# Token columns laid out batch by batch: eight whole and two rest attention tiles in place of twelve

## The chip, the cores and the metric

One core of one Trainium2 chip runs the whole program. The metric is the device time of one execution in microseconds (us). The kernel before takes 328.11 us, the median of three runs (327.42 to 329.26).

Engines are named as in the profile: PE (TensorE, the matrix engine), PEld (its weight loads), DVE (VectorE), ACT (ScalarE), POOL (GpSimd), SP (SyncE, which issues most transfers). PSUM is the memory that PE writes; its eight banks hold 512 fp32 columns for each of 128 partitions.

## The reference

```python
# 8 batches, 64 image tokens and 77 text tokens each (N = 141), C = 256, 16 heads of 16
h = patches(x) @ Wp.T + b + pos              # 64 tokens of 16*16*3 pixels
h = concat([h, txt], axis=1)                 # 8 x 141 x 256
def attn(x):                                 # on layernorm(h)
    q = softplus(gelu(x @ q_w1.T + q_b1) @ q_w2.T + q_b2)
    k = softplus(gelu(x @ k_w1.T + k_b1) @ k_w2.T + k_b2)
    v, g = gelu(x @ v_w.T + v_b), gelu(x @ g_w.T + g_b)
    z = 1 / (einsum('bhcn,bhc->bhn', q, k.sum(-1)) * SCALE + dim)
    A = einsum('bhcn,bhcm->bhnm', q, k)
    out = (einsum('bhnm,bhdm->bhdn', A, v) * SCALE + v) * z[:, :, None, :]
    return (out.reshape(bsz, ntok, dim) * g) @ p_w.T + p_b
h = h + attn(layernorm(h))
h = h + moe(layernorm(h))                    # top 2 of 8 experts (H = 352) and a shared one (704)
```

A is summed over the tokens of a batch, so the kernel computes it as 16x16 blocks of a 256x256 product of q and k per batch ("gram"), one block per head. The product's rows are contracted over tokens: how tokens lie on partitions decides how many matmuls that takes.

## The kernel before, in words

Five programs, one per engine, run side by side and wait for each other on semaphores. The order on each engine is written out by hand.

**Before attention.** Patches are loaded and turned (L1203), multiplied by the patch weights into four tiles of 128 image tokens, two batches each (L1240), and normalised. Text is loaded as eight tiles of 77 tokens, one per batch (`tx`, L392). Both are normalised token by token into `xn` (twelve tiles), and `xn_turn` (L1217) turns them so that tokens become columns: `xTh`, `xTl` hold, for both halves k of C, 1128 columns: first 512 image tokens, then 616 text tokens. h and l are the high and the low part of an fp32 value; a product of two such values is three fp32r matmuls (hh, hl, lh). Of the seven 256x256 attention weights six are split the same way.

**P1** (L1257 to 1275 on PE) is the first layer of q, k and v with channels on partitions: 3 chunks of `CW` = 376 columns, 3 weights, 2 halves m of the output, so 18 groups of 6 matmuls. ACT applies Gelu (L640), DVE splits q1 and k1 again (`split`, L826). PE goes on to the next group as long as the bank four groups back was read (`p1_c`). Text comes first, images last; the four image tiles are turned ahead of the fourth group (`IMAGES_AT`). PE waits for `pads` (zeros behind the last column) before the first group (L1256).

**g and layer 2.** `token_major` (L1277) takes 128 columns of the turned tokens as weights and gives [tokens, 256]. The gate g takes 12 tiles of 6 matmuls, and `layer2(v)` 12 tiles of 12 matmuls (q and k). A tile is either 128 image tokens (two batches) or the 77 text tokens of one batch (`cols`, L291; `tile_of`, L297): three per pair of batches. For each layer-2 tile DVE adds the bias (`soft_in`, L871), ACT computes three functions (`soft`, L606), and DVE joins them to the softplus (`soft_out`, L878).

**The loop over pairs of batches** (gp = 0 to 3; PE L1395, DVE L961, ACT L651). On PE: `gram` of both batches (per batch and half m one matmul over 64 image rows, L1304, and one over 77 text rows, L1305, both fp32); layer 2 of the next pair's first two tiles; `sums`; its third tile; `mix_turn` of the pair before the last one finished (L1341; it waits for a transfer); `spread` (L1317); `project` (L1357); `mixed` (L1325: values times the mixed matrix, 64 rows and 77 rows of output per batch, L1334 and L1337). On DVE in between: `masked`, `inverses`, `scaled`, `stream` (residual sum and statistics), and `gate_mix` (L912), the product with g into `ogi` and `ogt`.

**The way over DRAM.** SP writes `ogi` (64 partitions) and `ogt` (77 partitions) of each batch to `mix_dram` with 64-byte pieces (L433, L434), because the reference reshapes [heads, 16, tokens] without turning it back. After each odd batch it loads rows of 128 tokens back as `xs` (L372), which `mix_turn` needs one pair later, and after the last pair at once.

**POOL** sets constants, normalises four text tiles, and then in order: waits for the expert weights (`ld_we`), issues the 3.25 MB fill of `slot_dram` (L523), adds the projection bias to the residual `hb` (L530, nine tiles), and waits for the last layer-2 tile to clear padding.

Behind attention come the shared expert, routing, a scatter to slots, 25 slots of experts and the sum.

Of the kernel before, what the change touches and what calls it, by code (L numbers as in the profile page):

```python
# [12 lines left out]
P = 128  # L13
# [3 lines left out]
NT = 77  # L17
# [15 lines left out]
CW = T // NCH  # L33
XT = KC * T + P - NT + 1
SW = 384
TI = B // 2
TA = TI + B
# [14 lines left out]
def fused_layer(nc, x, txt, Wp, tok_b, q_w1, q_b1, q_w2, q_b2, k_w1, k_b1, k_w2, k_b2, v_w, v_b,  # L52
# [11 lines left out]
    with ExitStack() as ctx:  # L64
# [51 lines left out]
        vT = place("vT", [P, KC, T])  # L116
# [30 lines left out]
        g = place("g", [P, TA, C])  # L147
        qk = place("qk", [P, 2, 3, 2 * C])
        spy = place("spy", [P, 3, 2 * C])

        q1s = place("q1s", [P, 4, CW], where=[at[0], at[0] + 3 * 2 * C * 4])
# [8 lines left out]
        ogi = place("ogi", [P, 2, C])  # L160
        ogt = place("ogt", [P, 2, C])
        assert l0 + 4 * KC * C * 4 <= at[0]
# [13 lines left out]
        tx = place("tx", [P, B, C])  # L176
# [4 lines left out]
        at[0] += 32  # L181
        q1Tl = nc.alloc_sbuf_tensor_at("q1Tl", [P, XT], F32R, offset=hs0)
        assert hs0 + XT * 4 <= at[0]
# [26 lines left out]
        before = place("before", [P, P])  # L210
        blocks = place("blocks", [P, KC, P])
        ident2 = place("ident2", [P, KC, P])
        gb = place("gb", [P, C])
# [14 lines left out]
        dg = place("dg", [P, SLOTS])  # L228
        own = place("own", [P, SLOTS])
# [3 lines left out]
        cmps = place("cmps", [P, SLOTS, E])  # L233
        adr = place("adr", [P, TF, E])
        prd = place("prd", [P, 2, TF, E])
        posf = place("posf", [P, 2, TF])
        posu = place("posu", [P, 2, TF], U32)
        upto = place("upto", [P, E])
# [52 lines left out]
        def cols(u):  # L291

            if u < TI:
                return P, slice(u * P, (u + 1) * P)
            return NT, slice(B * NP + (u - TI) * NT, B * NP + (u - TI + 1) * NT)

        def tile_of(gp, j):  # L297

            return gp if j == 0 else TI + 2 * gp + j - 1
# [13 lines left out]
        P1 = [(c, w, m) for c in range(NCH - 1, -1, -1) for w in range(3) for m in range(KC)]  # L313
# [3 lines left out]
        DVE_TEXTS = 4  # L317
# [36 lines left out]
        def turned(f):  # L354

            w = 2 * NT if f < 4 else 2 * P
            c0 = B * NP + f * w if f < 4 else (f - 4) * w
            return c0, w

        def parts(x):  # L360
            return x[:, 0:KC * T].rearrange("p (k t) -> p k t", k=KC)
# [28 lines left out]
        def _(sp_):  # L390
# [30 lines left out]
            loaded = 0  # L421
            for b in range(B):
                v = mix_dram[b].rearrange("(h d n) -> d h n", h=HEADS, n=HD)
                r = (b % 2) * NP
                if b == B - 4:

                    sp_.wait_ge(sp, 3 * TI)
# [1177 lines left out]
```

## Time and profile before

| | |
|---|---|
| median of 3 runs | 328.11 us (327.42 to 329.26) |
| the profiled execution | 327.57 us, its span 325.8 us |
| PE busy | 281.1 us (86%), 1731 matmuls |
| DVE, ACT, POOL busy | 170.9 us, 133.9 us, 82.6 us |
| P1 on PE | 41.39 to 60.93 us |
| g and first layer-2 tiles | 60.93 to 73.82 us |
| loop over pairs, up to the shared expert | 73.82 to 142.73 us |
| granted clock of PE | 0.951 of full speed over the span |

The time stands 1.8 us above the span: what lies around the first and the last instruction. Line numbers are those of the kernel printed above. A row such as `84.18 0.62 PE ps L1334 x4` of the chain reads: from 84.18 us, for 0.62 us, the end was held up by four matmul instructions of line 1334.

### The profile page before, as it was taken

How to read it: one execution, taken by the hardware profiler on the slowest of the kernel's cores; microseconds unless marked ns; L12 is line 12 of the kernel's file. 1: busy time of each engine (PE TensorE's matmuls, PEld its weight loads, DVE VectorE, ACT ScalarE, POOL GpSimd, SP SyncE). 2: the span in 40 equal slices, each digit the busy share in tenths (PEclk: the TensorE clock that was granted, in tenths of full speed). 3: DMA queues.
4: the chain of work that ended last, by engine and by line, in shares of the span. 5: the costliest groups of instructions: out<-in, count | busy, mean ns of one | idle time of the engine just before them, and what ended most of it. 6: DMA issues, size and time to landing. Idle time of an engine off the chain costs nothing.

```text
span 325.8 us, 5461 instructions
## 1 busy us (share of the span) xinstructions
PE 281.1 (86%) x1731; PEld 255.1 (78%) x1732; DVE 170.9 (52%) x403; ACT 133.9 (41%) x250; POOL 82.6 (25%) x99
## 2 busy tenths in 40 slices
PE   2269999999889989499979999589999999999950
PEld 2158899998687866389969977379999999999920
DVE  0157766586657663884484379432433343434226
ACT  2023465596451703442743294023443444344300
POOL 9405100036000200000740688401322232223210
PEclk9999999999999987699999999958999999999995
DMA  5983129949232563590000122331222122210048
GB/s 180 215 242 147 38 73 352 394 168 344 51 53 27 156 115 42 145 267 0 0 2 1 70 97 74 82 39 50 76 81 66 54 66 74 75 57 26 2 149 277
DMA packets 46217, 36.09 MB, mean 111 GB/s; under 512 B 24661, under 2 KB 41782, under 8 KB 46183
## 3 DMA queue, kind: packets, MB, share of 16 engines
q1 hardware_dynamic: 41855, 24.45, 27.3%
q0 software_dynamic: 3280, 8.78, 8.1%
q10 hardware_dynamic: 1064, 2.62, 2.6%
q8 instruction: 11, 0.18, 0.2%
q14 instruction: 7, 0.06, 0.1%
HBM read 25.02 MB, written 12.42 MB: 115 GB/s over the span
## 4 chain that ended last, share of the span: by engine, by line
PE 64%; DMA 14%; POOL 6%; DVE 6%; issue 5%; ACT 2%; SPq 1%; ACTq 1%; POOLq 0%; DVEq 0%
PE ps L1514 16%; PE ps L1532 8%; PE ps L1429 8%; POOL slot_dram L549 6%; PE ps L1274 6%; PE ps L1284 5%; DMA xst<-in_x_dram 5%; DMA mix_dram<-ogt 4%; PE ps L1240 4%; PE ps L1522 3%; DMA xs<-mix_dram 2%; PE ps L1364 2%; PE ps L1479 2%; DVE hb L1170 2%; PE ps L1334 1%
## 5 line engine op out<-in xcount | busy, mean ns | idle before, releaser
L557 POOL DMA_INDIRECT y_dram<-sl_y,idx x25 | 24.6, 986 | 79.0 <-ACT sl_y L755 79.0
L1514 PE MATMUL ps<-w12h,sl_xTh 128*128 x100 | 35.8, 358 | 0.2 <-issue 0.2
L1144 DVE TENSOR_TENSOR sl_hTl<-ps,sl_hTh 128x384 fp32r<-128x384 f32 x25 | 13.9, 558 | 37.8 <-ACT sl_hTh L749 37.8
L1514 PE MATMUL ps<-w12l,sl_xTh 128*128 x100 | 33.6, 336 | 0.0
L1514 PE MATMUL ps<-w12h,sl_xTl 128*128 x100 | 33.5, 335 | 0.0
L755 ACT ACTIVATE sl_y<-ps,gate 128x256 f32<-128x256 f32 x25 | 11.9, 475 | 42.4 <-PE ps L1532 42.4
L549 POOL DMA_INDIRECT slot_dram<-xn,posu x18 | 22.2, 1233 | 19.5 <-issue 19.5
L1498 PE MATMUL ps<-ws,hsT 128*128 128x256 f32 (+3 forms) x108 | 26.9, 394 | 0.0
L1429 PE MATMUL ps<-x2Th,ws12h 128*128 128x384 f32 (+1 forms) x72 | 24.7, 344 | 2.2 <-DVE hsT L1015 2.2
L1498 PEld LDWEIGHTS ps<-ws,hsT 128*128 128x128 f32 (+3 forms) x108 | 18.7, 186 | 7.3 <-issue 5.3
L1429 PE MATMUL ps<-x2Th,ws12l 128*128 128x384 f32 (+1 forms) x72 | 24.1, 335 | 0.0
L1429 PE MATMUL ps<-x2Tl,ws12h 128*128 128x384 f32 (+1 forms) x72 | 24.1, 334 | 0.0
L1149 DVE TENSOR_TENSOR sl_h<-sl_s,ps 128x352 f32<-128x352 f32 x25 | 13.0, 522 | 20.0 <-PE ps L1514 20.0
L1532 PE MATMUL ps<-w3h,sl_hTh 128*128 x75 | 21.0, 280 | 0.0
L1532 PE MATMUL ps<-w3l,sl_hTh 128*128 x75 | 21.0, 279 | 0.0
L1532 PE MATMUL ps<-w3h,sl_hTl 128*128 x75 | 21.0, 279 | 0.0
L539 POOL TENSOR_TENSOR w12l<-w,w12h 128x1408 fp32r<-128x1408 f32 x3 | 9.6, 3239 | 44.4 <-ACT w12h L685 44.4
L1514 PEld LDWEIGHTS ps<-w12h,sl_xTh 128*128 128x128 f32 x100 | 20.0, 200 | 0.6 <-issue 0.6
L1514 PEld LDWEIGHTS ps<-w12l,sl_xTh 128*128 128x128 f32 x100 | 20.0, 200 | 0.0
L1514 PEld LDWEIGHTS ps<-w12h,sl_xTl 128*128 128x128 f32 x100 | 19.8, 198 | 0.0
L681 ACT ACTIVATE sil<-ps 128x384 f32<-128x384 f32 (+3 forms) x18 | 8.7, 484 | 22.1 <-PE ps L1429 22.1
L1015 DVE TENSOR_TENSOR hsT<-sil,ps 128x384 f32<-128x384 f32 (+3 forms) x18 | 9.8, 544 | 15.2 <-ACT sil L681 15.0
(232 smaller groups left out, 721.6 us busy)
## 6 DMA issues: line engine op xcount, KB each, us to landing
w<-in_L_ffn_W_dram SPq DMA_DIRECT2D x16, 352.0 KB, 7.7
slot_dram<-empty POOLq DMA_DIRECT2D x1, 3250.0 KB, 12.9
sl_x<-slot_dram SPq DMA_DIRECT2D x25, 128.0 KB, 2.0
w<-in_L_ffn_W_dram SPq DMA_DIRECT2D x8, 256.0 KB, 4.4
ws<-in_L_ffn_Ws_dram SPq DMA_DIRECT2D x2, 704.0 KB, 5.2
hb<-h_dram SPq DMA_DIRECT2D x1, 1024.0 KB
xs<-mix_dram SPq DMA_DIRECT2D x8, 128.0 KB, 2.0
yb<-y_dram SPq DMA_DIRECT2D x4, 256.0 KB, 5.1
```

The lines of the kernel that those rows point to most:

```text
L549: pool.indirect_dma_start(out=slot_dram, out_offset=bass.IndirectOffsetOnAxis(ap=posu[0:n, j, i:i + 1], axis=0), in_=xn2[0:n, i, :], in_of ...
L557: pool.indirect_dma_start(out=y_dram, out_offset=bass.IndirectOffsetOnAxis(ap=idx[:, s:s + 1], axis=0), in_=sl_y[:, s % 2, :], in_offset=N ...
L755: act.activation(sl_y[:, j, :], ps[:, 4 * j + 3, 0:C], ACT.Copy, scale=gate[:, bass.ds(s, 1)]).then_inc(sl_yr, 1)
L1144: dve.tensor_tensor(sl_hTl[:, j, :], ps[:, 4 * j + 2, 0:KH * P], sl_hTh[:, j, :], ALU.subtract).then_inc(sl_hl, 1)
L1149: dve.tensor_tensor(sl_h[:, j, :], sl_s[:, j, :], ps[:, 4 * j + 1, 0:H], ALU.mult).then_inc(sl_hr, 1)
L1240: ins = pe.matmul(ps[:, i, 0:C], patchT[:, kt, i * P:(i + 1) * P], wpT[:, kt, :], start=(kt == 0), stop=(kt == KP - 1))
L1274: ins = pe.matmul(ps[:, 4 + n % 4, 0:CW], lhs, rhs, start=(k + a == 0), stop=(k == KC - 1 and a == 2))
L1284: ins = pe.matmul(out, lhs[:, c128], rhs, start=(k + a == 0), stop=(k == KC - 1 and a == 2))
L1429: ins = pe.matmul(ps[:, PAIR[v % 2] + n, 0:rows_in(cs)], lhs[:, n, k, ms], rhs[:, k, cs], start=(k + a == 0), stop=(k == KC - 1 and a == 2))
L1498: ins = pe.matmul(ps[0:n, DOWN[i % 4], 0:C], hsT[0:r, c, k, c0:c0 + n], ws3[0:r, k, :], start=(k == 0), stop=(k == KS - 1))
L1514: ins = pe.matmul(ps[:, 4 * j + n, 0:H], x[:, j, k * P:(k + 1) * P], w[:, at12], start=(k == 0 and w is w12hf and x is sl_xTh), stop=(k == ...
L1532: ins = pe.matmul(ps[:, 4 * j + 3, 0:C], h[:, j, k * P:(k + 1) * P], w[:, at3], start=(k == 0 and w is w3hf and h is sl_hTh), stop=(k == K ...
```

## The change

1. Columns now lie batch by batch. Each half k has `TP` = 1280 columns: 8 units of 128 (64 image tokens and the first 64 text tokens of a batch, "whole"), then 8 slots of 32, in which the last 13 text tokens (`NR`) of each batch stand ("rest"); four batches make one rest unit. The slots' remaining 19 columns are zeros (`gaps`).
2. P1's three chunks are text (512 columns), rest (8 x 14 = 112 columns) and image (512), read as strided patterns (`grid`). The wait for `pads` moves to the second chunk; image columns are waited for at the third.
3. g takes 10 units, layer 2 takes 10: for the pairs 3, 2, 3, 2 (`SOFT_OF`).
4. `gram(gp)` does both batches: per half one matmul over 128 rows, then one over 13 rows in a 32-row part of the array, alternating between the two batches.
5. `mixed(gp)`: whole units give 128 output rows, the rests 32 rows each; `gate_mix` has three multiplies per pair for four, SP writes 128 and 13 partitions for 64 and 77.
6. Text is loaded as four tiles of 128 and one of 104 rows by three transfers for one; three tiles are normalised on DVE, two on POOL. `xn_turn` runs five times for six; the two weight turns 4 and 5 stand behind the fourth patch tile.
7. POOL adds the projection bias ahead of the wait for expert weights and the fill of `slot_dram`, after P1's last split.
8. Some tiles of routing share memory with constants of attention.

```diff
+NR = NT - NP
+NR2 = NR + NR % 2
+QUADS = P // 32
+UR = B // QUADS
+UT = B + UR
+RC = B * P
+TP = RC + UR * P
+XT = KC * TP
+CW = B * NP
+        def grid(x, k, kind):
+            v = x[:, k * TP:(k + 1) * TP]
+            if kind == "rest":
+                return v[:, RC:TP].rearrange("p (b n) -> p b n", n=32)[:, :, 0:NR2]
+            v = v[:, 0:RC].rearrange("p (b n) -> p b n", n=P)
+            return v[:, :, 0:NP] if kind == "image" else v[:, :, NP:P]
-        P1 = [(c, w, m) for c in range(NCH - 1, -1, -1) for w in range(3) for m in range(KC)]
+        P1 = [(c, w, m) for c in ("text", "rest", "image") for w in range(3) for m in range(KC)]
+        SOFT = [("rest", 0), ("whole", 0), ("whole", 1), ("whole", 2), ("whole", 3),
+                ("rest", 1), ("whole", 4), ("whole", 5), ("whole", 6), ("whole", 7)]
+        SOFT_OF = [(0, 1, 2), (3, 4), (5, 6, 7), (8, 9)]
...
-            sp_.dma_start(tx[0:NT, :, :], txt.rearrange("b t c -> t b c")).then_inc(ld_tx, 16)
+            pairs = txt.rearrange("(u j) t c -> j t u c", j=2)
+            for j in range(2):
+                sp_.dma_start(tx[j * NP:(j + 1) * NP, 0:TX - 1, :], pairs[j, 0:NP]).then_inc(ld_tx, 16)
+            sp_.dma_start(tx[0:B * NR, TX - 1, :], txt[:, NP:NT, :]).then_inc(ld_tx, 16)
...
-                sp_.wait_ge(at_g, 2 * b + 2)
-                sp_.dma_start(v[0:NP], ogi[r:r + NP, b % 2, :].rearrange("p (h n) -> p h n", n=HD)).then_inc(mix_out[b], 16)
-                sp_.dma_start(v[NP:N], ogt[0:NT, b % 2, :].rearrange("p (h n) -> p h n", n=HD)).then_inc(mix_out[b], 16)
+                sp_.wait_ge(at_g, 3 * (b // 2) + 1 + 2 * (b % 2))
+                sp_.dma_start(v[0:P], og[:, b % 2, :].rearrange("p (h n) -> p h n", n=HD)).then_inc(mix_out[b], 16)
+                sp_.wait_ge(at_g, 3 * (b // 2) + 2)
+                sp_.dma_start(v[P:N], ogr[q0:q0 + NR, :].rearrange("p (h n) -> p h n", n=HD)).then_inc(mix_out[b], 16)
...
+            pool.wait_ge(ld_hb, 32)
+            pool.wait_ge(p1_l, len(SPLITS))
+            pool.wait_ge(ld_b, 16 * BIASES)
+            for i in range(TF):
+                n = rows_of(i)
+                pool.tensor_tensor(hb[0:n, i, :], hb[0:n, i, :], pb[0:n, :], ALU.add).then_inc(hb_r, 1)
...
+                    dve.tensor_tensor(og[:, j, :], ps[:, 2 + j, 0:C], g[:, 2 * gp + j, :], ALU.mult).then_inc(at_g, 1)
+                    if j == 0:
+                        r0 = 2 * 32 * (gp % 2)
+                        dve.tensor_tensor(ogr[r0:r0 + 64, :], ps[r0:r0 + 64, 2, C:2 * C], g[r0:r0 + 64, B + gp // 2, :],
+                                          ALU.mult).then_inc(at_g, 1)
...
-            pe.wait_ge(pads, 6)
             for n, (c, w, m) in enumerate(P1):
                 if n == 0:
-                    pe.wait_ge(xn_l, 4)
+                    pe.wait_ge(xn_l, 2)
...
                 if n == len(P1) // NCH:
-                    pe.wait_ge(xn_l, 6)
+                    pe.wait_ge(xn_l, TEXT_TURNS)
+                    pe.wait_ge(pads, 7)
+                if n == 2 * len(P1) // NCH:
+                    pe.wait_ge(xn_l, len(TURNS))
...
+            def gram(gp):
+                pe.wait_ge(sp_q, SOFT_OF[gp][-1] + 1)
+                if gp:
+                    pe.wait_ge(at_m3, 2 * gp)
+                for b in (2 * gp, 2 * gp + 1):
+                    for m in range(KC):
+                        qc, kc = slice(m * P, (m + 1) * P), slice(C + m * P, C + (m + 1) * P)
+                        pe.matmul(ps[:, b % 2, qc], qk[:, b % QUADS, kc], qk[:, b % QUADS, qc],
+                                  start=(m == 0), stop=False, skip_group_check=True)
+                for m in range(KC):
+                    for b in (2 * gp, 2 * gp + 1):
+                        rows = slice(32 * (b % QUADS), 32 * (b % QUADS) + NR)
+                        u = kept("rest", b // QUADS)
+                        ins = pe.matmul(ps[:, b % 2, qc], qk[rows, u, kc], qk[rows, u, qc],
+                                        start=False, stop=(m == KC - 1), skip_group_check=True)
...
+                full(2 * gp)
+                pe.wait_ge(at_m3, 2 * gp + 2)
+                for m in range(KC):
+                    cs = slice(m * P, (m + 1) * P)
+                    for b in (2 * gp, 2 * gp + 1):
+                        c0, r0 = m * TP + RC + b * 32, 32 * (b % QUADS)
+                        ins = pe.matmul(ps[r0:r0 + 32, 2, C + m * P:C + (m + 1) * P], vT[:, c0:c0 + 32], mm3[:, b % 2, cs],
+                                        start=True, stop=True)
+                ins.then_inc(at_o, 1)
+                full(2 * gp + 1).then_inc(at_o, 1)
```

## Rows read from the trace of the kernel before

**Rows 1.** The page: slices of the span (PE, its clock), share of the chain by engine
```profile
PE   2269999999889989499979999589999999999950
PEclk9999999999999987699999999958999999999995
PE 64%; DMA 14%; POOL 6%; DVE 6%; issue 5%; ACT 2%; SPq 1%; ACTq 1%; POOLq 0%; DVEq 0%
```
**Rows 2.** Chain that ended last (start us, us, what), up to the first pair's end
```profile
45.61 15.48 PE ps L1274 x90
61.09 12.80 PE ps L1284 x108
...
76.81 0.42 PE ps L1305 x2
...
80.07 0.79 PE ps L1313 x8
...
84.18 0.62 PE ps L1334 x4
```
**Rows 3.** The same chain, transfers and the later pairs
```profile
88.90 4.99 DMA mix_dram<-ogt
...
96.09 0.45 PE ps L1349 x2
...
99.64 0.74 DVE hb L932 x2
...
104.12 4.08 DMA mix_dram<-ogt
...
110.36 0.44 PE ps L1349 x2
110.80 0.89 PE ps L1321 x8
111.70 1.79 PE ps L1364 x8
...
121.61 2.07 PE ps L1321 x8
...
137.22 3.29 PE ps L1364 x8
```
**Rows 4.** Timeline around P1's start (start, us, engine, line, operation)
```profile
39.73 0.60 ACT L583 ACTIVATE pwT<-ps 128x512 f32<-128x512 f32 x1
41.39 0.44 PE L1274 MATMUL ps<-xTh,wTh 128*128 128x376 f32 x1 [1.34 <-DVE q1Tl L855]
```
**Rows 5.** Timeline of DVE and SP in the loop
```profile
76.05 1.70 DVE L893 TENSOR_TENSOR mm<-mm,ident 128x256 f32<-128x256 f32 x1
...
113.31 0.69 DVE L883 SCALAR_TENSOR_TENSOR qk<-spy,spa 77x512 f32<-77x512 f32 x1 [0.56 <-ACT spa L615]
...
86.50 0.64 SPq L433 DMA_DIRECT2D mix_dram<-ogi  x1
...
101.94 0.59 SPq L433 DMA_DIRECT2D mix_dram<-ogi  x1
...
116.21 0.59 SPq L433 DMA_DIRECT2D mix_dram<-ogi  x1
...
126.61 0.59 SPq L433 DMA_DIRECT2D mix_dram<-ogi  x1
```
**Rows 6.** Timeline of POOL, then groups by line, first 130 us (busy us, mean ns)
```profile
70.25 1.64 POOL L523 DMA_DIRECT2D slot_dram<-empty  x1 [36.77 <-DMA w<-in_L_ffn_W_dram]
...
L1321 PE MATMUL ps<-ident,zr 128*128 128x128 f32 x32 | 5.2, 316 | 0.5 <-DVE zr L903 0.5
L530 POOL TENSOR_TENSOR hb<-hb,pb 128x256 f32<-128x256 f32 (+1 forms) x9 | 6.4, 747 | 0.0
```
**Rows 7.** Windows: stretch, length, PE busy, granted clock, DMA share, GB/s
```profile
92.60:96.40 3.80, 2.97 (x27) 1.00 0.22 68
107.50:110.90 3.40, 3.30 (x30) 1.00 0.25 75
119.00:121.60 2.60, 1.51 (x10) 0.61 0.72 67
121.60:125.70 4.10, 4.09 (x16) 0.50 0.25 64
```

More of the change, by code:

```diff
@@ L644, in _ @@
                 soft(v)
-            for u in range(TA):
+            for u in range(UT):
                 act.wait_ge(pg_b, u + 1)
-                r, _c = cols(u)
-                act.activation(g[0:r, u, :], g[0:r, u, :], ACT.Gelu).then_inc(pg_c, 1)
+                act.activation(g[:, u, :], g[:, u, :], ACT.Gelu).then_inc(pg_c, 1)
             act.preload_act_table_set("natural_log_exp_and_others")
             for gp in range(TI):
-                more = gp + 1 < TI
-                if more:
-                    soft(3 * gp + 3)
-                    soft(3 * gp + 4)
+                nxt = SOFT_OF[gp + 1] if gp + 1 < TI else ()
+                for v in nxt[0:2]:
+                    soft(v)
                 if gp >= 1:
                     mix_copy(gp - 1)
-                if more:
-                    soft(3 * gp + 5)
+                for v in nxt[2:]:
+                    soft(v)
             def deviations(i0, i1):
@@ L712, in _ @@
             act.wait_ge(ld_we, 16 * 4 * E)
[L713 removed]
+            act.wait_ge(at_g, 3 * TI)
             silu_up(4)
@@ L974, in _ @@
                 scaled(2 * gp + 1)
-                if more:
-                    soft_out(v + 1)
-                    soft_out(v + 2)
-                    if gp >= 1:
-                        stream(gp - 1)
-                gate_mix(2 * gp)
-                gate_mix(2 * gp + 1)
+                for v in nxt[1:]:
+                    soft_out(v)
+                if nxt and gp >= 1:
+                    stream(gp - 1)
+                gate_mix(gp)
             stream(TI - 2)
-            dve.wait_ge(at_o, B)
+            dve.wait_ge(at_o, 2 * TI)
             dve.memset(lg[:, :, :], 0.0).then_inc(lg_z, 1)
@@ L1382, in logits @@
                 ins.then_inc(r_l, 1)
-            for u in range(TA):
+            for u in range(UT):
                 if u == G_FIRST:
@@ L1388, in _ @@
                     pe.wait_ge(p1_l, len(SPLITS))
-                    for v in range(3):
+                    for v in SOFT_OF[0]:
                         layer2(v)
@@ L1410, in _ @@
                 spread(2 * gp + 1)
-                if gp >= 1 and more:
+                if gp >= 1 and nxt:
                     project(gp - 1)
-                mixed(2 * gp)
-                mixed(2 * gp + 1)
+                mixed(gp)
             def shared_up(v):
```

323 lines of the change are left out of this document (154 added, 169 removed).

## The prediction

> **What bounds the kernel now.** I read the page's slices and shares first [rows 1]: PE is at 9 tenths in most slices and holds 64% of the chain, so PE's own work is what mostly counts, but 14% of the chain is transfers. Then the chain in order of time. From 45.61 to about 80 us nothing but PE stands in it [rows 2]: 90 matmuls of P1 in 15.48 us, then 108 of g and layer 2 in 12.80 us, then the first gram. A matmul less is time less there. From pair 1 on it is another kernel [rows 3]: gate multiply, SP's issue, 4 to 5 us of transfer to `mix_dram`, about 2 us back, and only at 96.09 and 110.36 us goes PE's turn on. In pairs 1 and 2 PE's work is cover for a transfer, and to take it away gives idle time. After 119 us the granted clock goes to 0.50, 1.2 for 2.4 GHz [rows 7], and what is done then counts double. Everything behind 142.73 us (shared expert, routing, slots) is untouched and only starts earlier or later.
>
> So the sum goes by four places: start of P1, end of P1, first issue of SP for pair 0 (86.50 us before [rows 5]), last landing.
>
> **Start of P1: -0.5.** Before, PE starts at 41.39 us after a wait of 1.34 us on DVE's last padding memset [rows 4]. That wait and the fourth text turn go; what is late next is `pwT`'s copy on ACT (w_c 7). Weight turns 4, 5 and 6 now stand behind the fourth patch tile; ACT, which had `pwT` ready at 40.33 us [rows 4], does two weight copies of 0.6 us and one token copy ahead of it in a row, ready at about 40.85. Bounds -1.0 and +1.0; the upper one if the two added SP issues for text hold up the weights queued behind them. Text statistics on DVE (5 for 8) and POOL's tiles (2 for 4) are shorter and were covered.
>
> **P1: +5.2, the term that decides.** From the chain a matmul takes 15.48/90 = 0.172 us at 376 columns and 12.80/108 = 0.1185 us at 256 [rows 2], so 0.446 ns per column and almost nothing fixed; at 512 columns 0.233 us. Text and image: 72 x (0.233 - 0.172) = +4.4 us. The rest chunk has 36 matmuls of 112 columns, and no fp32r matmul under 256 columns stands in the trace. Bounds: by columns 0.050 us each. A matmul with one column costs (0.79 us for 8, [rows 2]) 0.10 us, which I read as the weight load it can't hide. Above: the trace's matmuls of 128 columns (spread, gram, mixed) all run as fp32 in two instructions, 32 for 16 calls of L1321 [rows 6] at 0.89/8 = 0.111 us [rows 3], so 0.222 us per product and 0.195 us for 112 columns. Everything split into three fp32r parts is at least 256 wide here, everything narrower is fp32; that makes me doubt that narrow fp32r is fast, and I take the upper end: 36 x (0.195 - 0.172) = +0.8, together +5.2. With 0.10 it is 36 x -0.072 = -2.6, together +1.8; with 0.050 exactly 0. ACT's Gelu and DVE's split of 512 columns (about 0.7 and 1.2 us) fit under a group of 1.4 us. P1 ends at 60.93 + 5.2 - 0.5 = 65.6.
>
> **g and first layer 2: -1.4.** Two g units of 6 go: 12 x 0.1185. The softplus of these three units has to be done by the gram; it follows layer 2, so shifts with it. POOL's bias (6.4 us [rows 6]) now runs from P1's last split, about 64.5 to 71 us, and the fill of `slot_dram`, which waited for the weights till 70.25 us [rows 6], starts at most 1 us later, and ends before SP's first write. Gain of the moved bias: the DVE add at 76.05 us took 1.70 us for 0.43 beside POOL [rows 5, 6], but that lay under layer 2: nothing on the path.
>
> **Pair 0 up to SP's first issue: -3.0.** Gram before: 16 instructions of 0.208 us (0.42 per two [rows 2]), twice the 0.111 us of spread at the same width [rows 3]. I read it as weight loads that aren't hidden when 64 and 77 rows alternate. After: 8 full-array ones at 0.111 = 0.9, and 8 in 32-row parts. If these run as now, 1.7; if they overlap in pairs, 0.8 to 1.0. I take 1.1: 2.0 for 3.33 = -1.3. Third layer-2 tile: 12 x 0.1185 = -1.4; `spread` then waits for DVE's `inverses`, with some 0.6 us open. `mixed`: before 16 at 0.155 us (0.62 for 4 [rows 2]) = 2.5; after 8 x 0.111 + 8 x (0.06 to 0.13) = 1.3 to 1.9. SP needs one multiply (0.43 us) before it issues, for two. Going through the order by these durations from the end of g gives 9.7 us to the issue where it was 12.8.
>
> The trace doesn't show overlap of array parts. The Trainium skill (TensorEngine Tiling (Array Packing), Key Properties) says that tiles can load and multiply in parallel but that a change of tiling mode drains the engine. By the first half the eight rest instructions would cost about 0.9 us; by the second the change, with two mode changes per gram where there were eight, gains on both. The 0.208 against 0.111 us [rows 2, 3] agrees with a price of changing, without proving it.
>
> First issue: 86.50 - 0.5 + 5.2 - 1.4 - 3.0 = 86.8, that is **+0.3**.
>
> **Pairs 1 and 2: -0.35 and -0.65, and 0.3 each for the transfers.** Pair 1 still has three softplus units: landing, turn, ACT copy, soft, join, stream as before (96.09 to 101.94 us [rows 3, 5]); one multiply less before the issue. Pair 2 has two, so stream begins at the end of project, 113.49 us, and not after the join that ran until 114.0 [rows 3, 5]. Layer 2's and the grams' savings count for nothing here. SP writes the same 64-byte pieces, 2256 per batch, but the last issue of a pair is 13 partitions for 77: 0 to -1 us a pair, I take -0.3. Two pairs: -1.6.
>
> **Clock: +1.3.** PE idled 0.83 us in 92.60 to 96.40 and 0.10 us in 107.50 to 110.90 with the full clock; in 119.00 to 121.60 it was busy 1.51 of 2.60 us and the clock fell to half [rows 7]. Afterwards it waits about 2 us in pair 1 and 3 us in pair 2 for `xs`. In pair 2 I expect it to fall for a part: spread 0.89 becomes 2.07, project 1.79 becomes 3.29 [rows 3], 2.7 us if all of both, half taken. Bounds 0 and 2.7.
>
> **Pair 3 to the last landing: -1.5 and -0.3.** PE's gram (-1.3) lets DVE's four mask operations of 0.43 begin earlier, but both batches' grams now end together, so only 0.5 us arrives at `sums`; mixed at half clock gives 0.7, one multiply 0.3. What follows (project, turns, shared expert) is as before.
>
> **Sum:** +0.3 - 1.6 + 1.3 - 1.8 = **-1.8 us**. The profiled execution took 327.57 us, so 325.8. It stands 0.5 us below the median, within the 327.42 to 329.26 us of the runs; I leave the forecast at 325.8. What can be told from no change is 0.5%, 1.6 us.
>
> **Rivals.**
> *Narrow matmuls are cheap* (0.10 us). The load bound says so; the kernel's own avoidance of them speaks against. P1 +1.8 for +5.2, all of it early and on PE's own path: 325.8 - 3.4 = 322.4. Chance 0.27.
> *Array parts don't overlap*, and the change doesn't do what it says in gram and mixed. For it: the 0.208 us per instruction of today with 64-row parts [rows 2]. Each gram 0.6 and each mixed 0.35 us more, on the path in pairs 0 and 3 only: +1.9, 327.7. Chance 0.13.
> *Idle time costs the clock in both middle pairs*: the other side. PE is short of work exactly ahead of spread and project. If the clock falls in pair 1 as well, project's end passes ACT's softplus as what is late: 0.45 + 2.07 + 3.5 us after landing for 3.55, so +2.4; pair 2 in full +2.7. With 5.1 for 1.3 the time is 329.6. It decides from the point where the clock falls before 96 us in pair 1. Against it: a layer-2 tile (1.4 us) still stands right ahead of that wait. Chance 0.12. The skill (TensorE: Matmul & The Clock Gate, Loop structure matters more than you think) warns of a matmul burst, then a wait for a transfer, then a cold burst; the row at 119 us agrees [rows 7], those at 92.60 and 107.50 show that short waits pass.
> The forecast itself has 0.48.
>
> **How the numbers follow.** The forecast's own range is 323.5 to 328; the rivals stretch it to 321.8 and 329.0, with the second and the third's lower part inside. Faster by over 0.5% (under 325.9): all of the first rival, half of the forecast, little of the others: 0.55. Within: 0.28, from the forecast's upper half and the second rival. Slower: 0.17, the third and tails of unnamed late waits at the start.
>
> **What would show it.** P1's rest chunk: 36 matmuls of 112 columns from first to last, 7.0 us (forecast) or 3.6 us. Start of P1 near 40.9. A gram near 2.0 us for 3.3, rest instructions in pairs. SP's first issue at 86.8. Waits of 2 to 3 us on `xs` ahead of L1349's successor, with the clock of these stretches. The stretch behind the shared expert's first matmul must be as long as before, 183 us; if it isn't, the clock or transfers behind attention moved, and the sum is wrong for a reason that isn't in it.

## The result, and the profile of the changed kernel

The changed kernel takes **317.15 us** (median of 4, 316.26 to 318.5) where the one before takes 328.44 (327.42 to 329.26): ratio 0.9645, 95% interval [0.9611, 0.9679]. A second set gave 317.88 us (6 executions, 315.48 to 319.43), 0.9682 [0.9641, 0.9723]. The forecast was 325.8 us, range 321.8 to 329.0: right in sign, far too timid. The profiled executions, 327.57 and 316.39 us, are 11.2 us apart, and that is the sum to explain. Ratios leave out executions more than 1.5% above the fastest of their kernel; the medians given here hold them.

The page: slices of the span (PE and its granted clock), and the shares of the chain.

```profile
PE   2359989999989875999799999499999999999940
PEclk9999999999999978799979999879999999999995
PE 63%; DMA 14%; DVE 7%; POOL 7%; issue 5%; ACT 2%; ACTq 1%; SPq 0%; POOLq 0%; DVEq 0%
```

The shares are within a point of those of before [rows 1]. They don't show where 11 us went; the chain in order of time does (start us, us, what):

```profile
41.34 4.38 PE ps L1315 x18
...
46.59 16.31 PE ps L1315 x90
62.90 11.51 PE ps L1324 x96
74.42 0.89 PE ps L1343 x8
75.31 0.64 PE ps L1350 x8
...
83.74 4.27 DMA mix_dram<-ogr
88.03 3.13 DMA xs<-mix_dram
...
113.17 2.08 PE ps L1367 x8
...
118.99 3.13 DMA mix_dram<-ogr
```

P1 is 108 matmuls (L1315) up to the first of g, which starts at 62.74 us in PE's timeline (the chain hands over 0.16 us later, in both kernels; the table below goes by the timeline). g and the first layer 2 are the next 96, the gram 1.53 us (L1343 whole, L1350 rests) against 3.33 [rows 2]. The transfers to `mix_dram` stand with 3.1 to 4.3 us where 4.08 and 4.99 stood [rows 3]. SP's issues, in the timeline of its queue:

```profile
83.33 0.37 SPq L477 DMA_DIRECT2D mix_dram<-og  x1
97.06 0.37 SPq L477 DMA_DIRECT2D mix_dram<-og  x1
109.18 0.37 SPq L477 DMA_DIRECT2D mix_dram<-og  x1
117.26 0.37 SPq L477 DMA_DIRECT2D mix_dram<-og  x1
```

These starts answer to those of before [rows 5] and cut the 11.2 us into pieces:

| stretch | before | after | measured | forecast |
|---|---|---|---|---|
| start of P1 (at us) | 41.39 | 41.34 | -0.05 | -0.5 |
| P1 | 19.54 | 21.40 | +1.86 | +5.2 |
| g, first layer 2 | 12.89 | 11.51 | -1.38 | -1.4 |
| pair 0, to SP's first issue | 12.68 | 9.08 | -3.6 | -3.0 |
| issue 0 to issue 1 | 15.44 | 13.73 | -1.71 | -0.65 |
| issue 1 to issue 2 | 14.27 | 12.12 | -2.15 | -0.95, clock +1.3 |
| issue 2 to issue 3 | 10.40 | 8.08 | -2.32 | -1.5 |
| issue 3 to last landing in `mix_dram` | 6.25 | 4.86 | -1.39 | -0.3 |
| from there to the end | | | -0.4 | 0 |

### The profile page after: what moved, and what is told of

It reads as the page before. It is cut to its first block, busy times and chain, and to the rows that moved or that the text cites. A ratio compares the mean times of both kernels' runs of the same rounds, so it can differ in the third digit from the quotient of the medians.

```text
span 314.6 us, 5338 instructions
## 1 busy us (share of the span) xinstructions
PE 268.8 (85%) x1689; PEld 244.4 (78%) x1690; DVE 163.5 (52%) x385; ACT 129.4 (41%) x241; POOL 81.1 (26%) x98
## 4 chain that ended last, share of the span: by engine, by line
PE 63%; DMA 14%; DVE 7%; POOL 7%; issue 5%; ACT 2%; ACTq 1%; SPq 0%; POOLq 0%; DVEq 0%
PE ps L1564 16%; PE ps L1582 9%; PE ps L1479 9%; POOL slot_dram L597 7%; PE ps L1315 7%; DMA xst<-in_x_dram 5%; PE ps L1324 4%; PE ps L1280 4%; DMA mix_dram<-ogr 3%; PE ps L1572 3%; DMA xs<-mix_dram 2%; PE ps L1417 2%; PE ps L1529 2%; DVE hb L1207 2%; DMA yb<-y_dram 1%
## 5 line engine op out<-in xcount | busy, mean ns | idle before, releaser
L1564 PE MATMUL ps<-w12h,sl_xTh 128*128 x100 | 35.0, 350 | 0.6 <-DVE sl_xTl L1148 0.6
L1564 PE MATMUL ps<-w12l,sl_xTh 128*128 x100 | 32.9, 329 | 0.0
L1564 PE MATMUL ps<-w12h,sl_xTl 128*128 x100 | 32.8, 328 | 0.0
L1479 PE MATMUL ps<-x2Th,ws12h 128*128 128x384 f32 (+1 forms) x72 | 25.5, 354 | 2.3 <-DVE hsT L1052 2.3
```

The lines of the kernel that those rows point to most:

```text
L1479: ins = pe.matmul(ps[:, PAIR[v % 2] + n, 0:rows_in(cs)], lhs[:, n, k, ms], rhs[:, k, cs], start=(k + a == 0), stop=(k == KC - 1 and a == 2))
L1564: ins = pe.matmul(ps[:, 4 * j + n, 0:H], x[:, j, k * P:(k + 1) * P], w[:, at12], start=(k == 0 and w is w12hf and x is sl_xTh), stop=(k == ...
```

## Experiments

Times of kernels compared in one set stand beside each other; the kernel before took 327.9 to 329.1 us (median) in each set.

**Matmuls alone** (`micro`): 24 matmuls of each width and form in a row.

> Only rows of matmuls, none of the layer: what one costs by itself, start to start, at the full clock. Theory 1 (weight load): an fp32r matmul of 112 columns costs 0.11 us because 128 columns of weights must be loaded behind it; then 64, 112 and 128 moving columns cost the same 0.11 us, 256 costs 0.119 us, and with 64 columns of weights 112 moving columns fall to about 0.06 us. Theory 2 (the stream is slower below 256 columns): the cost goes with the columns, 64 costs about 0.065, 112 costs 0.11, 192 about 0.19 us and 254 more than 256, whatever the weights. For fp32 of 128 columns: whole array 0.11 us an instruction; one row part of 13 rows again and again 0.2 us if a load can't hide under a matmul on the same rows, two row parts by turns 0.08 us; 64 rows again and again and 64 and 77 rows by turns 0.2 us both if that rule holds, and only the second 0.2 us if it is the change of tiling that costs.

The groups by form (out<-in, weights, moving tile, count | busy us, mean ns):

```profile
L58 PE MATMUL ps<-r 128*128 128x512 f32 x24 | 5.6, 391 | 0.0
L58 PE MATMUL ps<-r 128*128 128x112 f32 x24 | 2.9, 276 | 0.0
L58 PE MATMUL ps<-r 128*128 128x64 f32 x24 | 2.8, 274 | 0.0
L62 PE MATMUL ps<-r 128*64 128x112 f32 x24 | 1.6, 221 | 0.0
L82 PE MATMUL ps<-raw 77*128 77x128 f32 x12 | 3.5, 385 | 0.0
L82 PE MATMUL ps<-raw 64*128 64x128 f32 x12 | 3.5, 381 | 0.0
L86 PE MATMUL ps<-raw 77*128 77x128 f32 x24 | 2.8, 275 | 0.0
L70 PE MATMUL ps<-raw 13*128 13x128 f32 x24 | 2.9, 275 | 0.0
L74 PE MATMUL ps<-raw 13*128 13x128 f32 x24 | 1.6, 279 | 0.0
L90 PE MATMUL ps<-raw 128*32 128x128 f32 x24 | 2.8, 274 | 0.0
```

Two windows of the row L82 (us, PE busy, weight loads, DVE, ACT, POOL, granted clock, DMA share, GB/s):

```profile
100.80:103.70 2.90, 2.90 (x16) 2.06 (x15) 0.00 (x0) 0.00 (x0) 0.00 (x0) 1.00 0.00 0
104.10:106.70 2.60, 2.60 (x9) 1.91 (x9) 0.00 (x0) 0.00 (x0) 0.00 (x0) 0.50 0.00 0
```

Read the busy time over the count, not the mean, which counts the overlap twice. A narrow fp32r matmul costs 2.8 to 3.0 us for 24, 0.12 us, from 64 up to 256 columns, and half of it (1.6/24 = 0.067) with 64 columns of weights (L62). The price goes with the columns of weights and not with the moving ones, as a floor by the weight load would have it. It isn't so everywhere: fp32 with 32 columns of weights in one place (L90) costs 0.12 us as well.

Rows 64 and 77 by turns (L82) cost 0.208 us each as long as the clock is full (14 steps from 100.78 to 103.69 us), where 77 rows again and again cost 0.12 (L86). That is the 0.208 of the old gram to the digit: the alternation is its price. In the middle of this row, from 104.0 us on, the granted clock is half although PE never waits, so an average over the whole row mixes two clocks. Two 32-row groups by turns (L74) take 1.6/24 = 0.067 us for 0.12 (L70): they overlap.

**The narrow chunk twice** (`rest_twice`).

```diff
-                for k in range(KC):
+                for k in [*range(KC)] * (2 if c == "rest" else 1):
```

> Leaves nothing out; the rest chunk of P1 computes each of its matmuls of 112 columns twice (72 for 36, the second pass starts the same sum anew... each product is added twice, so the values of the nine rest rows are doubled). What a narrow fp32r matmul costs on the path, in the kernel itself. Theory 1 (a fixed floor of 0.112 us set by the weight load, as in the run of matmuls alone, and P1 wholly on PE's own path): P1's last 90 matmuls take 36 more by 0.112, P1 ends +4.0 us, SP's first issue +4.0 us, and the time 321.2 us for 317.2. Theory 2 (0.195 us, my forecast's price, hidden in the first run behind something else): +7.0 us, 324.2. Theory 3 (the rest chunk lies beside ACT's Gelu of the wide groups and is free): under +1.0 us, 317 to 318.

322.62 us (4 executions, 320.69 to 324.29), 0.9843 [0.9781, 0.9906]. In its chain P1's tail is `46.07 20.35 PE ps L1315 x126` for 16.31 with 90: 36 more in 4.04 us, 0.112 each. From P1's start to the first issue it is 46.00 for 41.99 us. The price of the run alone is the price in the kernel, and P1 hides nothing. In the profiled execution (320.69 us) a half clock in pair 2 (below) adds 1.7 us from the second issue to the third.

**One layer-2 tile of work more**, in pair 0 and in pair 2 (`extra_pair0`, `extra_pair2`).

The second has 9 for 4:

```diff
             def layer2(v):
+                if v == 4:
+                    for src, w in (((q1Th, q1Tl), QW2), ((k1Th, k1Tl), KW2)):
+                        token_major(ps[:, 4 + v % 2, 0:C], src, *SOFT[v], w)
```

> Leaves nothing out; 12 matmuls of 256 columns more (one layer-2 tile of work, into a bank that is started anew right behind) ahead of the first layer-2 tile of pair 0. The place where PE's own work is the chain. Theory 1: 12 x 0.12 = 1.4 us later at SP's first issue (84.8 for 83.3), all of it kept: +1.4 us, 318.6 us for 317.2. Theory 2 (transfers or DVE set the pair's end and PE's part is cover): less than +0.5 us.

> Leaves nothing out; the same 12 matmuls ahead of the last layer-2 tile, in pair 2, where PE waits about 3 us for the transfer back. Theory 1 (what PE does there is cover): no later issue in pairs 2 and 3, 0 us, 317.2 us. Theory 2 (an added idle time is what decides about the clock, the removed layer-2 tile was cover that protected it): the added work delays nothing and the clock's fall in pair 3 comes later or is shorter: -0.5 to -1.5 us. Theory 3 (the gain in pairs 1 and 2 came from the layer-2 tile that was removed there): +1.4 us, 318.6 us.

318.85 us (318.03 to 319.15) and 318.4 (316.5 to 319.14). In pair 0 the first issue comes 43.40 us after P1's start for 41.99: +1.41, all kept. In pair 2 issue to issue is 12.56 for 12.12 us: +0.44 for 1.44 us of work, in an execution whose P1 had begun 1.2 us late. Pair 0 is PE's own path; in pair 2 most of PE's work is cover, as forecast.

**64 partitions for 128** (`split64`), **77 cut into 64 and 13 in the kernel before** (`before_split`).

```diff
-                sp_.dma_start(v[0:P], og[:, b % 2, :].rearrange("p (h n) -> p h n", n=HD)).then_inc(mix_out[b], 16)
+                for q in (0, 64):
+                    sp_.dma_start(v[q:q + 64], og[q:q + 64, b % 2, :].rearrange("p (h n) -> p h n", n=HD)).then_inc(mix_out[b], 16)
```

In `split64` and `before_split` the waits that count `mix_out` go from 32 to 48 with the third issue; `before_split` cuts the write of `ogt` into rows 0 to 63 and 64 to 76 in the same way.

> After, with the 128-partition write to mix_dram issued as two of 64 partitions. First issue to the last landing was 6.3 to 7.4 us before and is 4.7 to 4.9 us after. Theory 1 (fewer and larger issues): 5.5 to 6.5 us again for pairs 0, 1 and 3, the kernel 3 to 4 us slower than after. Theory 2 (77 partitions were uneven over the engines, 64 and 128 are even): landing within 0.5 us of after, the kernel at most 1.5 us slower, from SP's extra issues of 0.4 us.

> Before, with the 77-partition write of each batch issued as 64 and 13 partitions. Theory 2 (uneven 77): first issue to last landing falls from 7.4 and 6.3 us to about 5.5, the kernel gets 2 to 3 us faster than before. Theory 1 (number of issues): nothing gained, 0 to 1.5 us slower.

`split64`: 320.94 us (318.37 to 323.55), 0.9725 [0.9651, 0.9798]. `before_split`: 327.71 (324.0 to 329.56), 0.9955 [0.9911, 1.0]. The time that an issue takes (SP's queue) and the time from it to the landing (chain) move in opposite directions here. In `split64`, last pair:

```profile
121.41 1.30 SPq L478 DMA_DIRECT2D mix_dram<-og  x2
122.76 0.64 SPq L480 DMA_DIRECT2D mix_dram<-ogr  x1
124.78 2.06 DMA mix_dram<-ogr
```

An issue of 64 partitions occupies SP 0.65 us, one of 128 only 0.37; but the issue of 13 behind it takes 0.8 to 2.0 us, and 0.64 behind two of 64. And from the last issue to the landing it is 2.06 us with 64, 64 and 13 (2.18 in `before_split`), 3.13 with 128 and 13, 4.02 with 64 and 77. First issue to landing in the last pair: 6.25 us before, 5.85 in `before_split`, 5.43 in `split64`, 4.86 in the changed kernel.

Neither theory of `split64` fits whole: the last landing is 0.57 us later than in the changed kernel, near theory 2, but the time is 3.8 us longer, as theory 1 said. The profiled executions are 5.1 us apart: 1.5 us are later landings in three pairs (first issue to `xs` 8.20 for 7.83 and 7.51 for 6.94, then the 0.57), 2.1 us the half clock in pair 2 (below), 0.7 us a later start of P1. `before_split` is 0.5 us faster, with an interval that touches 1: of theory 2's 2 to 3 us little came, though the landing is 0.4 us earlier in the last pair.

**The writes alone** (`micro_dma`), each form landed before the next is issued, then two batches in each of the three ways.

> Leaves the whole computation out: only writes of zeros in the layout of the head-split result (64-byte pieces), from 13, 64, 77, 96, 112 and 128 partitions, each landed before the next is issued, then the three ways to write two batches: 64 + 77 (before), 64 + 64 + 13, 128 + 13 (after). In the kernels the last landing came 4.0 to 5.0 us after the last issue of 77 partitions, 3.1 to 3.2 us after 128 and 13, 2.05 us after 64, 64 and 13. Theory 1 (the form decides: 64 partitions and fewer land in 2 us, more need longer, and 77 or 128 are no multiple that spreads over the queues): alone 13 and 64 land in about 2.0 us, 77 in 3.5 to 4, 128 in about 3; two batches take 6.0 to 6.5 us, 5.0 to 5.5 and 4.5 to 5 us from first issue to landing. Theory 2 (the amount decides: pieces per issue): 13 lands in under 2.0, 64 in 2.4, 77 in 2.6, 128 in 3.5 us, in proportion, and the three ways take the same within 0.3 us. Theory 3 (in the kernels it was other traffic, the layer weights on the same engines): alone all forms land in 2.0 to 2.3 us, and the three ways differ only by their issues, 0.4 to 0.6 us each.

Starts in SP's queue: one of 64 partitions, one of 77, and then the first issue of each round (48.19 is the last 77 of its round):

```profile
8.35 0.60 SPq L28 DMA_DIRECT2D out_dram<-z  x1
...
18.54 0.30 SPq L28 DMA_DIRECT2D out_dram<-z  x1
...
46.09 0.60 SPq L28 DMA_DIRECT2D out_dram<-z  x1
48.19 0.71 SPq L28 DMA_DIRECT2D out_dram<-z  x1
52.00 0.60 SPq L28 DMA_DIRECT2D out_dram<-z  x1
63.83 0.60 SPq L28 DMA_DIRECT2D out_dram<-z  x1
69.26 0.59 SPq L28 DMA_DIRECT2D out_dram<-z  x1
80.13 0.40 SPq L28 DMA_DIRECT2D out_dram<-z  x1
84.99 0.39 SPq L28 DMA_DIRECT2D out_dram<-z  x1
```

Two batches: 64 + 77 5.91 us (46.09 to 52.00), 64 + 64 + 13 5.43, 128 + 13 4.86. The last two are the kernels' own numbers; the first is 0.3 us under the 6.25. Alone, from issue to the next start, 13 partitions take 1.50 us, 64 2.50, 77 2.6, 96 2.5, 112 2.8, 128 3.0. Theory 1 has the three ways (5.91 a little under its range) and misses the single forms; theory 2 has their rise with the amount and is wrong on the ways; theory 3 falls. A single 77 isn't slow, it is even issued in 0.30 us. In a row its issue takes 0.61 to 0.80 us and the landing comes 3.8 us after the start of the last one (48.19); that pieces of the two batches queue up there is my reading, not a measurement. An issue of 13, 0.31 to 0.43 us alone, takes 0.87 to 0.93 behind one of 128: what the large issue saves is in part paid there. The form and number of issues are worth 5.91 - 4.86 = 1.05 us per pair; 0.3 to 0.7 us more in the kernel I can't assign.

The Trainium skill (DMA: Bandwidth & Descriptors, Why a DMA increments its semaphore by 16 and not by 1) says that a transfer uses as many engines, up to 16, as divide its outer dimension: 64 and 128 get 16, 77 gets 11, 13 gets 13. The trace bears the numbers out. Each single write has, beside its 16 pieces per partition, a few packets more (64 partitions, 8.35 to 10.86 us, then 77, 13.36 to 15.94 us):

```profile
DMA packets 1040, 0.07 MB, mean 26 GB/s; under 512 B 1040, under 2 KB 1040, under 8 KB 1040
DMA packets 1243, 0.08 MB, mean 31 GB/s; under 512 B 1243, under 2 KB 1243, under 8 KB 1243
```

That is 1024 + 16 and 1232 + 11; one of 128 has 2048 + 16 and one of 13 has 208 + 13. By pieces on the fullest engine, an estimate from the same section, two batches are 2 x (64 + 112) = 352 before, 288 either way after. That makes the old form the slowest, as measured, but gives no difference between 5.43 and 4.86 us, so it isn't the whole price.

**Order of the gram's rests** (`gram_order`): batch by batch, for half by half.

> After, with the eight rest matmuls of a gram ordered batch by batch, so that four in a row use the same 13 rows, in place of by turns. Theory 1 (parts of the array overlap by turns): the eight take 1.3 to 1.7 us for 0.69, pairs 0 and 3 each 0.7 us longer, 1 to 1.5 us in all, with pairs 1 and 2 hiding it. Theory 2 (the gain is only the missing changes between 64 and 77 rows): 0.69 us as now, no change in time.

317.87 us (317.59 to 319.54), 0.9696 [0.964, 0.9753]; the eight rest instructions take 0.64 us as in the changed kernel. By turns or not makes no difference in so short a row: theory 2 has the number. By the rows of `micro` eight should cost 0.5 us by turns and 0.9 on the same rows; why they don't in the gram stays open. So the alternation of the two batches isn't shown to be what makes the rests cheap in the gram.

**The residual bias where it was** (`bias_back`), **the same with a wait between POOL's adds** (`bias_gap`), **the moved bias alone in the kernel before** (`before_bias`).

In `bias_back` the block of change 7 stands behind the fill of `slot_dram` again; `bias_gap` has in addition:

```diff
             for i in range(TF):
+                if i:
+                    pool.wait_ge(hb_r, i)
                 pool.tensor_tensor(hb[0:n, i, :], hb[0:n, i, :], pb[0:n, :], ALU.add).then_inc(hb_r, 1)
```

> Leaves nothing out; POOL adds the residual bias behind the fill of the slot table again, as before the change, all else as changed. Theory 1 (my forecast: nothing on the path): within 0.5 us of 317.2; DVE's mask and layer-2 operations beside POOL's adds get slower (0.43 us to 0.6 to 1.7 us) but lie under matmuls. Theory 2 (part of the unforecast 3.3 us at SP's first issue is this move): the first issue comes 0.5 to 1.5 us later than 83.3, 317.9 to 318.9 us.

> Leaves nothing out; the residual bias behind the fill again, but each of POOL's nine adds waits until the one before is done. With the adds in a run one DVE operation with both inputs in SBUF stood 6.43 us (0.68 alone), as long as the run of 6.65 us. Theory 1 (DVE gets no turn as long as POOL's adds follow each other without a wait): with waits between them no DVE operation takes more than 2 us, and the time is 317 to 319 us, with no execution over 321. Theory 2 (DVE is shut out for the duration of each add, or the stall has another origin): an operation of 3 to 6 us is seen again, executions between 319 and 331 us.

> The kernel before with one part of the change: POOL adds the residual bias ahead of the fill of the slot table, from P1's last split. Leaves nothing out. Before, one operation of DVE with both inputs in SBUF took 1.70 us for 0.43 beside POOL's nine adds, under layer 2. Theory 1 (my forecast: nothing on the path): 328.4 us, within 0.5 us. Theory 2 (a DVE operation with both inputs in SBUF waits for POOL's whole run of adds, and it is chance which one meets it; with the bias put back in the changed kernel one took 6.43 us): the worst executions go, the median falls by 0.5 to 1.5 us, 327 to 328 us. Theory 3 (the adds now meet DVE's softplus products): 329 to 334 us.

`bias_back`: single executions 319.11, 320.94, 325.58, 326.79 and 330.75 us, the widest spread of all, beyond both theories. `bias_gap`: 319.46 to 320.88 in four executions, median 320.28. `before_bias`: 328.03 beside 328.14, ratio 0.9993 [0.9957, 1.0028]. Timeline of `bias_back` (the execution of 330.75 us):

```profile
72.97 6.65 POOL L578 TENSOR_TENSOR hb<-hb,pb 128x256 f32<-128x256 f32 x9
78.46 1.16 POOL L578 TENSOR_TENSOR hb<-hb,pb 104x256 f32<-104x256 f32 x1
72.61 6.43 DVE L921 SCALAR_TENSOR_TENSOR qk<-spy,spa 128x512 f32<-128x512 f32 x1
79.43 2.07 PE L1343 MATMUL ps<-qk 128*128 128x128 f32 x8 [5.04 <-DVE g L998]
```

One softplus product, 0.68 us elsewhere, ends at 79.04 us, inside the last of POOL's nine adds (the second row above is that add by itself): it stood through eight of them. Behind it DVE's order holds up g, g holds up the gram, PE stands 5.04 us and goes on at half clock. In the kernel before, too, the 1.70 us operation [rows 5] ends at 77.75 us inside the last add, which starts at 77.44. With waits between the adds the slowest such operation is

```profile
76.23 0.98 DVE L933 TENSOR_TENSOR mm<-mm,ident 128x256 f32<-128x256 f32 x1
```

and no execution is above 321 us: theory 1 holds on the stall, so the run without a wait is what makes it. (Two of five executions of `bias_back` were as fast, so four good ones by chance are unlikely, not impossible; the stall itself was seen in one trace.) The 2 to 3 us that `bias_gap` keeps over the changed kernel are a later first issue (43.43 us after P1's start for 41.99), in part by slower DVE work, and a half clock in pair 2 (98.43 to 112.25 us from issue to issue, 13.82 for 12.12). In the changed kernel POOL adds from 62.24 to 68.55 us, when every DVE operation reads PSUM (`spy<-ps`, `g<-ps`) and none is longer than alone. Before, the operation that met the run lay under layer 2 [rows 5], and there the move is worth nothing. The Trainium skill (SBUF — State Buffer, Who interferes with whom) says that a DVE instruction with two SBUF inputs contends with a GpSimd instruction that reads SBUF. The operands agree; how long one can stand the section says for other modes only, one instruction, and here it was eight.

**The clock in pair 2.** The changed kernel again, for its spread (`after_again`):

> The changed kernel as it is, once more, for the spread of its single executions and as the neighbour of the two that follow. In the traces so far PE stood still 1.92 us (changed kernel, clock stayed full), 2.03 us (rest_twice, clock fell to half, spread and project took 4.3 us for 2.7) and 2.06 us (gram_order, stayed full) within about 3 us of pair 2. Theory 1 (the fall in pair 2 is at the edge, decided by tenths of a microsecond): single executions lie between 316 and 319 us and part into those with and without a fall, about 2 us apart. Theory 2 (the spread comes from the start, where x lands 0 to 1.3 us later): pair 2 is at full clock in the profiled execution, and the spread is the same but from another place.

317.88 us, single executions 315.48 to 319.43, not in two heaps. The profiled one (318.24) kept the clock. So run-to-run spread has more than this one source: theory 1 isn't borne out by it. Another source is the start: P1 begins between 40.85 and 42.64 us in the traces of kernels that are the same up to there. The traces do show the fall, in the kernels' PE timelines:

| kernel | PE idle in the two waits on `xs` | spread + project |
|---|---|---|
| extra_pair2 | 0.80 us | 2.9 (full) |
| after | 0.82 + 1.10 = 1.92 | 2.68 (full) |
| warm | 0.77 + 1.21 = 1.98 | 5.14 (half) |
| rest_twice | 0.87 + 1.16 = 2.03 | 4.30 (falls) |
| bias_gap | 0.83 + 1.20 = 2.03 | 4.17 (falls) |
| gram_order | 0.84 + 1.22 = 2.06 | 2.68 (full) |
| bias_back | 0.86 + 1.22 = 2.08 | 4.30 (falls) |
| after_again | 0.81 + 1.27 = 2.08 | 2.68 (full) |
| extra_pair0 | 0.93 + 1.17 = 2.10 | 5.11 (half) |
| split64 | 1.51 + 0.71 = 2.22 | 4.83 (half) |

A window of the changed kernel (us, PE busy, weight loads, DVE, ACT, POOL, granted clock, DMA share, GB/s):

```profile
101.50:104.50 3.00, 1.08 (x8) 0.76 (x8) 1.22 (x5) 2.42 (x5) 1.53 (x1) 1.00 0.50 127
```

That is the wait ahead of pair 2's spread: PE busy for a third, clock full. In pair 3 spread takes 2.08 us at half clock, as before [rows 3, 7].

So the fall that the forecast put into pair 2 does happen, for 1.5 to 2.5 us, in six of these ten; the changed kernel's profiled executions escaped it twice. The length of the two waits doesn't order them: 1.98 us lost the clock and 2.08 us kept it. The three with under 1 us (`extra_pair2`, and `warm_p2` and `warm_low` below with 0.74 and 0.77) all kept it. What decides at 2 us stays open, and idle time is not the only thing that does: in `micro` the clock fell in the row of 64 and 77 rows by turns, in which PE never waited.

**Idle matmuls against the half clock** (`warm`), **with pair 2 filled too** (`warm_p2`), **and one DVE operation moved** (`warm_low`).

`busy` is called with 4 behind gram(3), 2 behind its sums, 2 ahead of and 11 behind project(2). In `warm_low` DVE's `shared_low(0)` stands ahead of `stream(TI - 2)`, and no longer behind `normed(0, ...)`.

```diff
+            def busy(n):
+                for _ in range(n):
+                    pe.matmul(ps[:, 5, :], wTh[:, QW2, 0, 0:P], wTh[:, QW2, :, :].rearrange("p k c -> p (k c)"),
+                              start=True, stop=True)
```

> Leaves nothing out; adds 19 matmuls of 512 columns whose result nobody reads, at places where PE waits in pair 3: 4 behind the last gram's softplus wait, 2 behind its sums, 2 ahead of and 11 behind the projection of pair 2 (under the last transfer). Theory 1 (the half clock behind 109 us is caused by PE's waiting and costs about 1.2 us at spread, 1.0 us at mixed and 1.8 us at the projection behind the last landing): the clock stays full, fillers that aren't wholly hidden cost about 1 us, -2 to -4 us, 313 to 315 us. Theory 2 (the clock falls whatever is done there, or the fillers delay as much as they give back): 316.5 to 319 us.

> Leaves nothing out; as the kernel with the 19 idle matmuls, and with the 12 matmuls of one more layer-2 tile ahead of the last one, in pair 2, which took PE's idle time ahead of spread from 1.92 to 0.80 us without delaying the issue. Theory 1 (edge in pair 2): fast executions as those with the idle matmuls alone, slow ones gone, spread under 1 us, median 0.5 to 1 us lower. Theory 2 (pair 2 isn't at the edge): no difference between the two.

> Leaves nothing out; the kernel with the idle matmuls and the filled pair 2, in which the last landing came at 117.95 to 124.7 us but the shared expert still began at 131.5 us (132.1 in the changed kernel), because DVE worked without a gap from 121.1 to 131.5 us. Here DVE computes the low part of the first shared weight (1.7 us) before the residual of pair 2, in its gap of 2.8 us. Theory 1 (DVE has become what bounds the end of attention): the shared expert begins 0.6 us earlier, 130.9 us, and the time is 315.5 to 317 us. Theory 2 (the gap isn't usable, since ACT's high part comes at 120.45 us): the residual is late by 1.1 us, and what is gained is lost, 317 to 318 us. Neither gives 2%: what the clock gains ahead of it is kept only where DVE has room.

`warm`: 317.07 us (7 executions, 313.93 to 322.95), 0.9613 [0.9572, 0.9653]. `warm_p2`: 317.31 (315.54 to 319.93), 0.9681 [0.9633, 0.973]. `warm_low`: **314.91** (7, 314.36 to 317.3), 0.9587 [0.9546, 0.9629]. In pair 3 the idle matmuls did what theory 1 of `warm` said, spread takes 1.16 us for 2.08; its 313 to 315 us came in two of seven executions, not in the median. The profiled `warm` (322.95 us, the slowest of the seven) fell to half clock in pair 2, `warm_p2` did not, yet their medians don't differ: theory 1 of `warm_p2` isn't confirmed. The chains of `warm_p2` and then `warm_low`, at the end of attention:

```profile
127.74 1.67 DVE ws12l L965
...
130.21 1.08 PE ps L1420 x4
131.51 2.33 PE ps L1492 x12
```

```profile
120.54 0.06 DVE ws12l L965
...
127.12 1.67 DVE ws12l L965
...
129.60 1.08 PE ps L1420 x4
...
130.90 2.35 PE ps L1492 x12
```

In the changed kernel the projection behind the last landing is `125.79 3.61 PE ps L1417 x8`, at half clock; the idle matmuls bring it to 1.99 us. But DVE then works without a gap from 121.1 to 131.5 us and keeps nearly all of it: the shared expert starts at 131.51 for 132.08. One operation put into DVE's gap brings 130.90, 0.6 us, as theory 1 said, and DVE has become what bounds the end of attention. (The 117.95 us in that expectation is my misreading: it is the landing for pair 2's rows, the last came at 124.7.) Behind it, the profiled executions differ by 2 us: 184.7 us to the end in `warm_p2` and `warm_low` for 182.5 in the changed kernel, with a granted clock of 0.72 for 0.91 in the routing stage (150.60 to 168.90 us in `warm_low`, 151.8 to 170.1 in the changed kernel). By the medians only `warm_low` is clearly below the changed kernel, by about 0.8%, its interval overlapping one of the changed kernel's two by 0.002 and not the other. It has the lowest median of these kernels.

## Why the prediction was wrong

**P1, the term that decides: +5.2, measured +1.86.** The step that failed is the price of 36 matmuls with 112 columns. I had two rows to go by, 0.10 us, the weight load of a one-column matmul, and 0.195 us from fp32's two instructions, and chose the wrong one. I took the upper one on the ground that the kernel nowhere has narrow fp32r, which is no row. Measured 0.112 by doubling in the kernel, and 0.12 with its tail in a row of its own; 3.3 us of the miss. With it rival 1 has the mechanism, and its own term of +1.8 was met to 0.1. Text and image at 512 columns were right (0.2275 us for 0.233).

**Transfers: -0.9 in three pairs, measured -4.5**, the largest miss. First issue to `xs` landed: 9.55 to 7.83 in pair 0, 8.38 to 6.94 in pair 1; first issue to the last landing 6.25 to 4.86. The failed step is "the same 64-byte pieces, so -0.3": I priced the bytes, and not how the issues cut them. Four issues of 64 and 77 partitions against 128 and 13 are worth 1.05 us on their own. My row [rows 5] had the issue times, and I asked only about the last one.

**The rest of pairs 1 and 2.** Landing to issue went from 5.89 to 5.90 in the first and to 5.18 in the second; forecast -0.35 and -0.65. The multiply less in pair 1 bought nothing.

**Clock: +1.3, measured 0.** The mechanism is real, as six other traces show; that the profiled executions of the changed kernel escaped it looks like chance, which no run here resolves. A half was a fair share to take, and its 2.7 us at full fall is near the largest seen, 2.5.

**Pair 0: -3.0, measured -3.6.** Right in kind. The gram took 1.53 us for my 2.0, by the eight rests in 0.64 us for 1.1. Rival 2 (parts don't overlap) is refuted by its price, 0.6 us more per gram, and by the rows of `micro`.

**Pair 3: -1.5, measured -2.3.** I let only 0.5 us of the gram's saving arrive at the sums. From issue to spread it went from 5.40 to 3.99 us. The gram saved 1.8 of its 3.3 us; the mechanism that I named then took part of it back: before, the first batch's masks were done while the second gram ran, now all four wait for its end (gram's end to the last sums 0.97 us before, 1.72 after). So 1.0 us arrived at the sums, for 0.5. The other 0.4 is the clock, which has no place in this term: the sums took 1.03 us at falling clock before and 0.62 after.

**The moved bias: nothing on the path.** True for the kernel before (`before_bias`), not as a statement on the change: behind the new schedule the same adds at the old place stall DVE. The forecast was right by its number and blind to what it protects from. In the table it has no row, since the change brings both together.

**Start of P1: -0.5, measured -0.05.** `xst` landed 1.0 us later (17.14 for 16.11) and took back what the text turn gave. P1 was released by DVE's split of the turned text, done at 41.27 us, and not by ACT's copy of `pwT`, which I had as last; that came at 41.23 (forecast 40.85), so the two are a tie.

**Behind attention 0, measured -0.4**, near enough. Sum of the misses: P1 3.3, transfers 3.7, clock 1.3, pairs 0 and 3 1.4, behind attention 0.4, less 0.45 at the start and 0.3 for the multiply: 9.35 of 9.4 us. My range had stopped at the rival that corrects only one of them. At its other end the third rival's own 329.6 us stood outside the 329.0 that I gave.

## What to carry to other kernels

Price an operation that the trace lacks by the mechanism's own row (here the weight load), not by what the kernel avoids. For a write in many small pieces count the issues and their partitions before the bytes, and read first issue to landing as one number. Before you move a run of GpSimd adds, or leave it in place under a new schedule, look which DVE operations with two SBUF inputs the new schedule puts beside it.

## What the runs showed of the hardware

- In a row of issues one of 128 partitions takes SP 0.37 to 0.40 us, one of 64 0.57 to 0.76: half as many partitions cost more to issue. But an issue of 13 takes 0.87 to 0.93 behind one of 128, 0.63 behind one of 64 (`micro_dma`, `split64`). Alone, 77, 96 and 112 take 0.30 to 0.33 us, 13 0.31 to 0.43, 64 still 0.60.
- A single write of 77 partitions has 11 packets beyond its pieces, one of 13 has 13, those of 64 and 128 have 16 (`micro_dma`).
- fp32 instructions over 64 and 77 rows by turns take 0.208 us at full clock, over either alone 0.12; two 32-row groups by turns 0.067, and the same for two 32-column groups (1.5 us for 24). One 32-column group again and again costs 0.12, as much as 128 columns.
- A DVE operation with two SBUF inputs stood 6.43 us, until the last of nine GpSimd adds in a row, 0.98 at most when the adds waited for each other.
- PE stood 2.08 us in two pieces and kept its clock (`after_again`), and 1.98 us in another kernel and lost it (`warm`); in `micro` it lost the clock at 104.0 us without a wait.
